# The attention's branch, two streams of 128 x 256 values, is read by its statistics and its addition in the PSUM bank instead of from a copy in SBUF

## The chip, the cores and the metric

The kernel runs on the 8 cores of one Trainium2 chip. Every core runs the same program on 2 of the 16 sequences ("streams" 0 and 1 in the code), each of 256 tokens of 128 features. The time is that of the slowest core, in device microseconds (us). The engines of a core are PE (TensorE, matmuls), DVE (VectorE), ACT (ScalarE) and POOL (GpSimd); SP issues the loads and stores. Each engine works through its own list of instructions in order, and semaphores hold one back until another has done its part.

## The reference

Two transformer layers, each an attention and a mixture of experts, each wrapped in two layer norms without weights:

```python
def _layernorm(x, axis=-1, eps=1e-05):
    m = jnp.mean(x, axis=axis, keepdims=True)
    v = jnp.var(x, axis=axis, keepdims=True)
    return (x - m) / jnp.sqrt(v + eps)

x = x + _layernorm(_L0_attn_ref(_layernorm(x), w_qkv, w_out, b_out))   # softmax attention, 16 heads of 64
x = x + _layernorm(_L0_ffn_ref(_layernorm(x), ...))                    # 8 experts of 256, top 2, and a shared one
x = x + _layernorm(_L1_attn_ref(_layernorm(x), ...))                   # linear attention with gates
x = x + _layernorm(_L1_ffn_ref(_layernorm(x), ...))                    # 16 experts of 64, top 2, and shared ones
```

What an attention or an expert block returns, before it is normalised and added to x, is called its *branch*. The change concerns the branch of the first line, the softmax attention.

## The kernel before, in words

All of a core's data stays in SBUF. A stream is two tiles of 128 tokens by 128 features. Weights and activations are split into a high and a low part, and one product is three matmuls (`product`, L150 to L152).

The program has no loop over stages: every engine's list is written out by hand in one order, in which the softmax attention of stream 1 is interleaved with stream 0's step from attention to experts, and later stream 0's experts with stream 1's step. The eight PSUM banks are given out by a table, `HOMES`, which names the bank of every matmul result. `take` (L416), called before PE writes a result, makes PE wait for the release of whatever was in that bank before.

The attention of a stream goes, pair of heads by pair (g = 0 to 15, eight for each stream; u = 2g and 2g+1 are the heads): queries and keys (`project_qk`, split by ACT in `qk_hi`, L954, and by DVE in `qk_lo`, L1616), scores on PE (`scores`, L473), their row maxima on DVE (`maxima`, L1620), exponentials on ACT (L961), the inverse sums on DVE (`inverse_sums`, L1625), their product on POOL (L1312), a transpose on PE (L492), the sum over values (`mix`, L504) and the output projection. The projected output is brought to SBUF by ACT with its bias (`make_outT`, L995), and PE transposes it back to tokens in rows (`transpose_back`, L523). This is the branch. For stream 0 it lies in bank 7, for stream 1 in bank 0.

Then follows, on DVE but for one step: `take_branch` (L1525) copies the bank to the buffer `y`, 128 x 256, and releases the bank; `stat_rows` (L1490) makes the statistics of each of the two tiles, `stat_means` (L1495) and `stat_vars` (L1499) mean and variance; POOL raises the variance to -1/2 (`inverse_stds`, L1306); `add_branch` (L1530) adds the branch times that factor to x, tile by tile. After it come the statistics of the new x, `make_y` (L1510), PE's `transpose_y` (L448) and the experts.

What is next in the two banks: bank 7 is next written by `scores(12)`, the fifth pair of heads of stream 1 (`("score", 24): 7` in the table); bank 0 is next written by `up_b(5)`, one of the two up projections of group 5 of stream 0's experts (`("b", 5): 0`). Both wait, by `take`, for the semaphore `branch_taken`. The branches of the other blocks are read in their banks already. In the expert stage `prod(m)` (L1801) multiplies the two up projections of group m, which DVE does, `silus(m)` (L1008) is ACT's half, `weigh(m)` (L1825) applies the gates; `chunk_piece` (L1585 on DVE, L1330 on POOL) makes the low part of a piece of the next weights.

Of the kernel before, what the change touches and what calls it, by code (L numbers as in the profile page):

```python
# [30 lines left out]
N = 256  # L31
TT = N // P
# [47 lines left out]
STAT_NO, Y_NO, BACK_NO, TAKE_NO = {}, {}, {}, {}  # L80
# [89 lines left out]
def build(nc, a, out):  # L170
    with ExitStack() as ctx:  # L171
        def sb(name, shape, dt=F32):
            return ctx.enter_context(nc.sbuf_tensor(name, shape, dt))

        def sem(name):
            return ctx.enter_context(nc.semaphore(name))
# [6 lines left out]
        y = sb("y", [P, STREAMS, TT, P])  # L183
# [95 lines left out]
        outT_done, back_done, branch_taken = sem("outT_done"), sem("back_done"), sem("branch_taken")  # L279
# [32 lines left out]
        def home(what, *key):  # L312

            if (what, *key) in HOMES:
                return HOMES[(what, *key)]
            if what == "score":
                return 1 + key[0] % 3
            if what in ("a", "b"):
                return 1 + (2 * key[0] + (what == "b")) % 3
            if what == "v":  # L320
                return 4 + key[1] % 2
            if what == "t":
                return 4 + key[0] % 2
            if what in ("proj", "cross", "state"):
                return (1 if key[0] else 4) + key[-1]
            if what == "cum":
                return 3 if key[0] else 4
            if what == "map":
                return 4 if MOE[key[0]][0] and MAP_NO[key[0]] % 2 else 7
            return {"o": 6, "down": 6, "sum": 7, "oT": 4}.get(what, 0)  # L330

        def at(what, *key):
            return bank[home(what, *key)]

        def tile(v, t):
            return v[:, t * P:(t + 1) * P]
# [7 lines left out]
        def branch_at(stage, n):  # L344
            return at("out", n) if stage == 3 else at("back", stage, n)
# [1127 lines left out]
        def _(dve):  # L1473
            own = Steps(dve, dve_step)

            def stat_rows(stage, n, kind):
                if kind == "branch":
                    if stage == 1:
                        dve.wait_ge(branch_taken, TAKE_NO[stage, n] + 1)
                    elif stage == 3:  # L1480
                        dve.wait_ge(lin_out_done, n + 1)
                    else:
                        dve.wait_ge(back_done, BACK_NO[stage, n] + 1)
                elif stage == 0:
                    dve.wait_ge(x_loaded[n], 16)
                else:
                    x_ready(stage, n)
                for t in range(TT):
                    src = x[:, n, t, :] if kind == "y" else branch_of(stage, n, t)
                    own.done(dve.bn_stats(stats[:, n, t, :], src), "rows", stage, n, kind)  # L1490
# [10 lines left out]
            def x_ready(stage, n):  # L1501

                own.after("x", stage, n)
                if stage != 1:
                    dve.wait_ge(branch_taken, TAKE_NO[stage, n] + 1)

            def make_y(stage, n):
                dve.wait_ge(rstd_ready, STAT_NO[stage, n, "y"] + 1)
# [8 lines left out]
                    .then_inc(yT_lo_ready, 1)  # L1517

            def branch_of(stage, n, t):
                return y[:, n, t, :] if stage == 1 else tile(branch_at(stage, n), t)  # L1520

            def take_branch(n):

                dve.wait_ge(back_done, BACK_NO[1, n] + 1)
                dve.tensor_copy(y[:, n, :, :], at("back", 1, n)[:, 0:N].rearrange("p (t d) -> p t d", t=TT)).then_inc(branch_taken, 1)  # L1525

            def add_branch(stage, n):
                dve.wait_ge(rstd_ready, STAT_NO[stage, n, "branch"] + 1)
                for t in range(TT):
                    ins = dve.scalar_tensor_tensor(out=x[:, n, t, :], in0=branch_of(stage, n, t),  # L1530
                                                   scalar=rstd["branch"][:, n, t:t + 1], in1=x[:, n, t, :],
                                                   op0=ALU.mult, op1=ALU.add)
                    if t < TT - 1 or stage == 1:
                        own.done(ins, "x", stage, n)
                    else:
                        ins.then_inc(branch_taken, 1)
# [11 lines left out]
            def take_shift(n):  # L1548
                own.after("shift", 3, n)
                x_ready(3, n)  # L1550
                for t in range(TT):
                    own.done(dve.tensor_scalar(x[:, n, t, :], x[:, n, t, :], shift[:, n, t:t + 1], None, ALU.subtract), "shifted", n)

            def last_norm(n):
                dve.wait_ge(rstd_ready, STAT_NO[4, n, "branch"] + 1)
                for t in range(TT):
                    ins = dve.tensor_scalar(y[:, n, t, :], branch_of(4, n, t), mean_var["branch"][:, n, t, 0:1],  # L1557
                                            rstd["branch"][:, n, t:t + 1], ALU.subtract, ALU.mult)
                    if t < TT - 1:
                        own.done(ins, "last", n)  # L1560
                ins.then_inc(branch_taken, 1)
# [18 lines left out]
            def chunk_piece(k):  # L1580
                j, r = divmod(k, 3)
                cols = slice(r * PIECE, (r + 1) * PIECE)
                hi, lo = chunk_parts(CHUNKS0 + j)
                dve.wait_ge(chunk_hi_done, CHUNKS0 + j + 1)
                dve.tensor_tensor(lo[:, cols], chunk_raw(CHUNKS0 + j)[:, cols], as32(hi[:, cols]), ALU.subtract)\  # L1585
                    .then_inc(chunk1_lo_done, 1)
# [31 lines left out]
            def maxima(u):  # L1618
                dve.wait_ge(s_done, u // 2 + 1)
                dve.tensor_reduce(neg_max[:, u % 4, :], at("score", u)[:, :].rearrange("p (q k) -> p q k", q=2), AX, ALU.max,  # L1620
                                  negate=True).then_inc(max_done, 1)

            def inverse_sums(u):
                dve.wait_ge(exp_done, u + 1)
                dve.reciprocal(inv_sum[:, u % 4, :], row_sum[:, u % 4, :]).then_inc(inv_done, 1)  # L1625
# [167 lines left out]
            def prod(m):  # L1793
                layer, n, j = MOE[m]
                dve.wait_ge(silu_done, m + 1)
                dve.wait_ge(b_done, m + 1)
                if m >= H_RING:
                    dve.wait_ge(h_lo_done, m - H_RING + 1)
                src = at("b", m)
                if layer == 0:  # L1800
                    ins = dve.tensor_tensor(h[m % H_RING][:, :], src[:, :], silu[m % 2][:, :], ALU.mult)  # L1801
                else:
                    for i, s in enumerate(GROUPS[layer][j]):
                        cols = slice(i * N, (i + 1) * N)
                        ins = dve.scalar_tensor_tensor(out=h[m % H_RING][:, cols], in0=src[:, cols],  # L1805
                                                       scalar=small[:, SMALL["be3"]][:, s:s + 1], in1=silu[m % 2][:, cols],
                                                       op0=ALU.add, op1=ALU.mult)
                ins.then_inc(prod_done, 1)
# [70 lines left out]
            def lin_attend(n, t, i):  # L1879
# [7 lines left out]
                dve.tensor_tensor(by_entry[:, heads, :, :], s, q, ALU.mult).then_inc(qs_done, 1)  # L1887

            stat_rows(0, 0, "y")
            stat_means(0, 0, "y")  # L1890
            stat_vars(0, 0, "y")
# [3 lines left out]
            split_qk(0, 1)  # L1895
            split_v()
            stat_rows(0, 1, "y")
            stat_means(0, 1, "y")
            qk_lo(0)
# [67 lines left out]
            qk_lo(11)  # L1967
            maxima(21)
            inverse_sums(20)
            take_branch(0)  # L1970
            maxima(22)
            inverse_sums(21)
            stat_rows(1, 0, "branch")
            qk_lo(12)
            stat_means(1, 0, "branch")
            stat_vars(1, 0, "branch")
            maxima(23)
            add_branch(1, 0)
            inverse_sums(22)
            maxima(24)  # L1980
# [53 lines left out]
            chunk_piece(3)  # L2034
            chunk_piece(4)
            chunk_piece(5)
            take_branch(1)
            prod(2)
            stat_rows(1, 1, "branch")
            prod(3)  # L2040
# [2 lines left out]
            weigh(1)  # L2043
            chunk_piece(6)
            add_branch(1, 1)
            prod(4)
            stat_rows(1, 1, "y")
# [42 lines left out]
            weigh(13)  # L2090
            prod(14)
            add_branch(2, 0)
            stat_rows(2, 0, "y")
            stat_means(2, 0, "y")
# [227 lines left out]
```

## Time and profile before

| | |
|---|---|
| median of 3 runs | 198.59 us (198.13 to 198.6) |
| the profiled execution, its own time | 198.95 us |
| its span on the slowest core (core 7) | 197.2 us; the other cores 193.7 to 197.1 us |
| outside the span | 1.75 us |
| PE busy | 169.4 us (86%) |
| DVE busy | 148.1 us (75%) |
| ACT busy | 132.4 us (67%) |
| POOL busy | 111.9 us (57%) |

The span runs from the first to the last instruction of the core. A row of the timeline gives start and duration; a duration reaches to the end of the writing, so on every engine the next row may start a little before the one ahead has ended. "x2" merges instructions of one kind. The brackets say how long the engine stood idle before the row, and which instruction ended that. "issue" there is a stop that no semaphore explains. PE's busy time overlaps itself in this way most of all: rows of 0.28 us follow each other every 0.12 us.

### The profile page before, as it was taken

The numbers are of one execution on the slowest core, as the hardware profiler recorded it, in microseconds if no ns is written. First come the engines' busy times: TensorE is split into PE (matmuls) and PEld (weight loads), VectorE is DVE, ScalarE is ACT, GpSimd is POOL, SyncE is SP. The second block draws the span as 40 slices with busy tenths as digits, with TensorE's granted clock in tenths as the row PEclk, the third lists the DMA queues.
The fourth block names the chain that finished last, engine by engine and source line by source line (L and its number), as shares of the span: only waits on it lengthen the run. The fifth ranks groups of instructions, "written<-read, shape, count | busy, mean of one in ns | idle before, by whom it ended". The sixth has DMA issues, their size and how long they took to land. (4 is left out here: it accounts for less than half of the span.)

```text
span 197.2 us, 4115 instructions; the slowest of 8 cores (193.7 to 197.2 us)
## 1 busy us (share of the span) xinstructions
PE 169.4 (86%) x1318; PEld 143.8 (73%) x1318; DVE 148.1 (75%) x444; ACT 132.4 (67%) x339; POOL 111.9 (57%) x148
## 2 busy tenths in 40 slices
PE   0179999999999998999999999997799998775970
PEld 0079877887786885897989999993594987674850
DVE  1278656568556967769998969988778688998973
ACT  2246899999999999999735674750130169984720
POOL 1043464749979996770437698767115145458641
PEclk9999999999999999999999999999999999999996
DMA  5882500300331230312000000000000000000001
GB/s 88 219 313 55 202 7 0 120 3 2 120 125 29 94 120 0 123 38 83 5 0 0 3 0 0 3 0 2 3 0 0 0 3 0 3 0 0 3 2 53
DMA packets 3701, 8.98 MB, mean 46 GB/s; under 512 B 352, under 2 KB 1504, under 8 KB 3680
## 3 DMA queue, kind: packets, MB, share of 16 engines
q1 hardware_dynamic: 3392, 8.39, 14.0%
q10 hardware_dynamic: 288, 0.33, 0.8%
q8 instruction: 11, 0.18, 0.4%
q14 instruction: 10, 0.08, 0.2%
HBM read 8.45 MB, written 0.26 MB: 44 GB/s over the span
## 5 line engine op out<-in xcount | busy, mean ns | idle before, releaser
L1345 POOL TENSOR_TENSOR hw_lo<-h,hw_hi 128x512 fp32r<-128x512 f32 (+1 forms) x28 | 31.4, 1140 | 17.9 <-ACT hw_hi L1022 17.2
L1312 POOL TENSOR_SCALAR probs<-probs,inv_sum 128x256 f32<-128x256 f32 x64 | 29.6, 476 | 12.0 <-DVE inv_sum L1625 11.9
L150 PE MATMUL bank<-yT_hi,up_hi 128*128 128x256 f32 x108 | 31.6, 293 | 0.8 <-DVE x L1530 0.4
L961 ACT ACTIVATE probs<-bank,neg_max 128x256 f32<-128x256 f32 x64 | 31.1, 536 | 1.7 <-DVE neg_max L1620 1.7
L152 PE MATMUL bank<-yT_hi,up_lo 128*128 128x256 f32 x108 | 30.2, 279 | 0.0
L151 PE MATMUL bank<-yT_lo,up_hi 128*128 128x256 f32 x108 | 30.2, 279 | 0.0
L1620 DVE TENSOR_REDUCE neg_max<-bank 128x2 f32<-128x512 f32 x32 | 21.3, 681 | 4.9 <-PE bank L473 4.9
L1022 ACT ACTIVATE hw_hi<-h 128x512 fp32r<-128x512 f32 (+1 forms) x28 | 17.0, 615 | 8.0 <-DVE h L1825 3.3
L150 PEld LDWEIGHTS bank<-yT_hi,up_hi 128*128 128x128 f32 x108 | 20.5, 189 | 1.5 <-DVE x L1530 0.6
L975 ACT ACTIVATE pT<-bank 128x512 f32<-128x512 f32 x32 | 20.2, 662 | 0.4 <-PE bank L492 0.4
L151 PEld LDWEIGHTS bank<-yT_lo,up_hi 128*128 128x128 f32 x108 | 20.4, 189 | 0.0
L152 PEld LDWEIGHTS bank<-yT_hi,up_lo 128*128 128x128 f32 x108 | 20.3, 188 | 0.0
L492 PE MATMUL bank<-const,probs 128*128 128x128 f32 x128 | 19.5, 278 | 0.0
L1825 DVE TENSOR_TENSOR h<-bank,h 128x512 f32<-128x512 f32 x24 | 16.2, 686 | 3.2 <-PE bank L576 2.5
L961 ACT ACTIVATION_READ_ACCUMULATOR probs<-bank,neg_max 128x1 f32 x64 | 17.2, 270 | 0.0
L504 PE MATMUL bank<-pT,values 128*64 128x256 f32 x128 | 16.9, 390 | 0.2 <-issue 0.2
L492 PEld LDWEIGHTS bank<-const,probs 128*128 128x128 f32 x128 | 14.3, 141 | 3.5 <-issue 1.9
L150 PE MATMUL bank<-hw_hi,down_hi 128*128 128x256 f32 x54 | 15.8, 292 | 0.7 <-DVE h L1805 0.3
L1008 ACT ACTIVATE silu<-bank 128x512 f32<-128x512 f32 x18 | 10.7, 594 | 6.8 <-DVE h L1801 5.2
L152 PE MATMUL bank<-hw_hi,down_lo 128*128 128x256 f32 x54 | 15.2, 282 | 0.0
L151 PE MATMUL bank<-hw_lo,down_hi 128*128 128x256 f32 x54 | 15.2, 281 | 0.0
L918 ACT ACTIVATE yT_hi<-bank 128x256 fp32r<-128x256 f32 x8 | 3.1, 390 | 17.0 <-PE bank L448 17.0
(207 smaller groups left out, 505.8 us busy)
## 6 DMA issues: line engine op xcount, KB each, us to landing
raw<-in_w SPq DMA_DIRECT2D x9, 576.0 KB, 3.8
raw<-in_w_qkv SPq DMA_DIRECT2D x3, 256.0 KB, 8.4
raw<-in_w_qkv SPq DMA_DIRECT2D x1, 512.0 KB, 8.5
raw<-in_w_out SPq DMA_DIRECT2D x1, 512.0 KB, 9.3
small<-in_small SPq DMA_DIRECT2D x1, 431.0 KB, 9.7
const<-in_const SPq DMA_DIRECT2D x1, 269.0 KB, 9.4
x<-in_x SPq DMA_DIRECT2D x2, 128.0 KB, 6.5
raw<-in_w_qkv ACTq DMA_DIRECT2D x1, 256.0 KB, 6.0
```

What stands on the lines that cost most here:

```text
L150: pe.matmul(out, wh, xh, start=start, stop=False)
L151: pe.matmul(out, wh, xl, start=False, stop=False)
L152: return pe.matmul(out, wl, xh, start=False, stop=stop)
L492: ins = pe.transpose(b[:, j * N + q * P:j * N + (q + 1) * P], probs[:, u % 4, q * N + j * P:q * N + (j + 1) * P], ident)
L504: ins = pe.matmul(b[DH * head:DH * head + DH, 0:N], v, pT[:, (2 * g + head) % 4, j * N:(j + 1) * N], start=(j == 0), stop=(j == 1))
L961: ins = act.activation(probs[:, u % 4, q * N:(q + 1) * N], at("score", u)[:, q * N:(q + 1) * N], ACT.Exp, bias=neg_max[:, u % 4, q:q + 1], ...
L975: act.activation(pT[:, u % 4, :], at("t", u)[:, :], ACT.Copy).then_inc(t_read, 1)
L1022: act.activation(h_w[m % W_RING][0][:, 0:w], h[m % H_RING][:, 0:w], ACT.Copy).then_inc(h_hi_done, 1)
L1312: ins = pool.tensor_scalar(v, v, inv_sum[:, u % 4, q:q + 1], 1.0, ALU.mult, ALU.mult)
L1345: pool.tensor_tensor(h_w[m % W_RING][1][:, cols], h[m % H_RING][:, cols], as32(h_w[m % W_RING][0][:, cols]), ALU.subtract)\
L1620: dve.tensor_reduce(neg_max[:, u % 4, :], at("score", u)[:, :].rearrange("p (q k) -> p q k", q=2), AX, ALU.max, negate=True).then_inc(max_ ...
L1825: dve.tensor_tensor(v, g, v, ALU.mult).then_inc(h_done, 1)
```

## The change

`take_branch` goes, with its two calls. `stat_rows` waits for the transposed branch itself (`back_done`) and reads it in the bank; `add_branch` reads the bank too, and it is now the second tile's addition that raises `branch_taken`, and so releases the bank. `x_ready`, which the statistics of the new x call, waits for that semaphore besides. `HOMES`, the order of the other instructions and everything on the other engines stay.

```diff
--- before.py
+++ after.py
@@ -1475,9 +1475,7 @@
 
             def stat_rows(stage, n, kind):
                 if kind == "branch":
-                    if stage == 1:
-                        dve.wait_ge(branch_taken, TAKE_NO[stage, n] + 1)
-                    elif stage == 3:
+                    if stage == 3:
                         dve.wait_ge(lin_out_done, n + 1)
                     else:
                         dve.wait_ge(back_done, BACK_NO[stage, n] + 1)
@@ -1501,8 +1499,7 @@
             def x_ready(stage, n):
 
                 own.after("x", stage, n)
-                if stage != 1:
-                    dve.wait_ge(branch_taken, TAKE_NO[stage, n] + 1)
+                dve.wait_ge(branch_taken, TAKE_NO[stage, n] + 1)
 
             def make_y(stage, n):
                 dve.wait_ge(rstd_ready, STAT_NO[stage, n, "y"] + 1)
@@ -1517,12 +1514,7 @@
                     .then_inc(yT_lo_ready, 1)
 
             def branch_of(stage, n, t):
-                return y[:, n, t, :] if stage == 1 else tile(branch_at(stage, n), t)
-
-            def take_branch(n):
-
-                dve.wait_ge(back_done, BACK_NO[1, n] + 1)
-                dve.tensor_copy(y[:, n, :, :], at("back", 1, n)[:, 0:N].rearrange("p (t d) -> p t d", t=TT)).then_inc(branch_taken, 1)
+                return tile(branch_at(stage, n), t)
 
             def add_branch(stage, n):
                 dve.wait_ge(rstd_ready, STAT_NO[stage, n, "branch"] + 1)
@@ -1530,7 +1522,7 @@
                     ins = dve.scalar_tensor_tensor(out=x[:, n, t, :], in0=branch_of(stage, n, t),
                                                    scalar=rstd["branch"][:, n, t:t + 1], in1=x[:, n, t, :],
                                                    op0=ALU.mult, op1=ALU.add)
-                    if t < TT - 1 or stage == 1:
+                    if t < TT - 1:
                         own.done(ins, "x", stage, n)
                     else:
                         ins.then_inc(branch_taken, 1)
@@ -1967,7 +1959,6 @@
             qk_lo(11)
             maxima(21)
             inverse_sums(20)
-            take_branch(0)
             maxima(22)
             inverse_sums(21)
             stat_rows(1, 0, "branch")
@@ -2034,7 +2025,6 @@
             chunk_piece(3)
             chunk_piece(4)
             chunk_piece(5)
-            take_branch(1)
             prod(2)
             stat_rows(1, 1, "branch")
             prod(3)
```

The first place, on DVE, stream 0's branch (bank7). Before (L1525 is the copy, L1490 the statistics, L1616 `qk_lo(12)`, L1530 the addition):

```order
L1625 RECIPROCAL inv_sum<-row_sum 128x2 [waits exp_done]
L1525 COPY y<-bank7 128x256 [waits back_done]
L1620 TENSOR_REDUCE neg_max<-bank0 128x2 [waits s_done]
L1625 RECIPROCAL inv_sum<-row_sum 128x2 [waits exp_done]
L1490 BN_STATS stats<-y 128x6 [waits branch_taken]
L1616 TENSOR_TENSOR qk0_lo<-bank1,qk0_hi 128x512 [waits qk_hi_done]
L1495 BN_AGGR mean_var_branch<-stats 128x2 [waits dve_step]
L1499 TENSOR_SCALAR var_eps<-mean_var_branch 128x2 [waits dve_step]
L1620 TENSOR_REDUCE neg_max<-bank2 128x2 [waits s_done]
L1530 SCALAR_TENSOR_TENSOR x<-y,rstd_branch,x 128x128 [waits rstd_ready]
```

And now (line numbers are those of the changed file: L1488 statistics, L1608 `qk_lo(12)`, L1522 addition):

```order
L1617 RECIPROCAL inv_sum<-row_sum 128x2 [waits exp_done]
L1612 TENSOR_REDUCE neg_max<-bank0 128x2 [waits s_done]
L1617 RECIPROCAL inv_sum<-row_sum 128x2 [waits exp_done]
L1488 BN_STATS stats<-bank7 128x6 [waits back_done]
L1608 TENSOR_TENSOR qk0_lo<-bank1,qk0_hi 128x512 [waits qk_hi_done]
L1493 BN_AGGR mean_var_branch<-stats 128x2 [waits dve_step]
L1497 TENSOR_SCALAR var_eps<-mean_var_branch 128x2 [waits dve_step]
L1612 TENSOR_REDUCE neg_max<-bank2 128x2 [waits s_done]
L1522 SCALAR_TENSOR_TENSOR x<-bank7,rstd_branch,x 128x128 [waits rstd_ready]
```

The copy is gone, and the statistics stand where they stood, with the wait that the copy had.

PE's list at the first place, the same in both kernels (L523 writes the branch, the L473 rows on bank7 and bank6 are `scores(12)`):

```order
L473 MATMUL bank2<-qk1_hi,qk1_lo 128x256
L523 MATMUL bank7<-const,outT0 128x128 [waits outT_done]
L492 MATMUL bank3<-const,probs 128x128 [waits t_read,probs_ready]
L504 MATMUL bank5<-pT,values1 64x256 [waits exp_done,v_read,t_read]
L492 MATMUL bank4<-const,probs 128x128 [waits exp_done,probs_ready]
L473 MATMUL bank7<-qk0_hi 128x256 [waits branch_taken,t_read,qk_lo_done,qk_hi_done]
L473 MATMUL bank6<-qk0_hi 128x256
```

Nothing moved here; `scores(12)` waited for `branch_taken` before too. What raises that semaphore is another instruction.

The second place, on DVE, stream 1's branch (bank0). Before (h2, h3 are `prod(2)` and `prod(3)`, h1<-bank6 is `weigh(1)`, down1_lo a `chunk_piece`):

```order
L1525 COPY y<-bank0 128x256 [waits back_done]
L1801 TENSOR_TENSOR h2<-bank4,silu0 128x512 [waits b_done,silu_done]
L1490 BN_STATS stats<-y 128x6 [waits branch_taken]
L1801 TENSOR_TENSOR h3<-bank3,silu1 128x512 [waits b_done,silu_done]
L1495 BN_AGGR mean_var_branch<-stats 128x2 [waits dve_step]
L1499 TENSOR_SCALAR var_eps<-mean_var_branch 128x2 [waits dve_step]
L1825 TENSOR_TENSOR h1<-bank6,h1 128x512 [waits map_done,prod_done]
L1585 TENSOR_TENSOR down1_lo<-raw,down1_hi 128x384 [waits chunk_hi_done]
L1530 SCALAR_TENSOR_TENSOR x<-y,rstd_branch,x 128x128 [waits rstd_ready]
```

And now:

```order
L1793 TENSOR_TENSOR h2<-bank4,silu0 128x512 [waits b_done,silu_done]
L1488 BN_STATS stats<-bank0 128x6 [waits back_done]
L1793 TENSOR_TENSOR h3<-bank3,silu1 128x512 [waits b_done,silu_done]
L1493 BN_AGGR mean_var_branch<-stats 128x2 [waits dve_step]
L1497 TENSOR_SCALAR var_eps<-mean_var_branch 128x2 [waits dve_step]
L1817 TENSOR_TENSOR h1<-bank6,h1 128x512 [waits map_done,prod_done]
L1577 TENSOR_TENSOR down1_lo<-raw,down1_hi 128x384 [waits chunk_hi_done]
L1522 SCALAR_TENSOR_TENSOR x<-bank0,rstd_branch,x 128x128 [waits rstd_ready]
```

Here too the copy alone is gone, and the rows up to the addition follow in the old order.

PE's list at the second place, the same in both (L523 writes the branch; then up projections of groups 4, 3, 5, 6, 4 and 5; the row on bank0 is `up_b(5)`, the last one the first of the down projections):

```order
L523 MATMUL bank0<-const,outT1 128x128 [waits silu_done,outT_done]
L150 MATMUL bank2<-yT0_hi,up00_hi 128x256 [waits o_lo_done]
L150 MATMUL bank3<-yT0_hi,up01_hi 128x256 [waits chunk0_lo_done,gT_lo_ready]
L150 MATMUL bank5<-yT0_hi,up00_hi 128x256 [waits silu_done]
L150 MATMUL bank4<-yT0_hi,up00_hi 128x256 [waits prod_done]
L150 MATMUL bank1<-yT0_hi,up01_hi 128x256 [waits silu_done]
L150 MATMUL bank0<-yT0_hi,up01_hi 128x256 [waits branch_taken]
L150 MATMUL bank6<-hw0_hi,down0_hi 128x256 [waits h_done,chunk0_lo_done,h_lo_done,h_hi_done]
```

The order stands; `up_b(5)` waits for the same semaphore, which the second addition (L1522) now raises in place of the copy (L1525).

## Rows read from the trace of the kernel before

**Rows 1.** The core's busy time by stage; us, then PE, PEld, DVE, ACT, POOL, PEclk

```profile
60.00:64.00 4.00, 3.83 (x40) 2.66 (x36) 2.98 (x10) 4.00 (x13) 3.68 (x7) 1.00 0.20 32
64.00:78.00 14.00, 13.80 (x117) 10.66 (x115) 10.99 (x29) 14.00 (x42) 12.48 (x20) 1.00 0.23 76
```

**Rows 2.** Timeline of PE, first place: start us, us, engine, line, out<-in

```profile
60.46 0.44 PE L523 MATMUL bank<-const,outT 128*128 128x128 f32 x2
...
63.10 0.39 PE L473 MATMUL bank<-qk_hi 64*128 64x256 f32 x2 [0.17 <-issue]
...
65.40 0.28 PE L152 MATMUL bank<-yT_hi,wk_lo 128*128 128x256 f32 x1
```

**Rows 3.** Timeline of DVE, first place, same columns; in brackets the idle before

```profile
60.93 0.42 DVE L1525 COPY y<-bank 128x256 f32<-128x256 f32 x1 [1.00 <-PE bank L523]
...
61.27 0.68 DVE L1620 TENSOR_REDUCE neg_max<-bank 128x2 f32<-128x512 f32 x1
...
62.33 0.67 DVE L1616 TENSOR_TENSOR qk_lo<-bank,qk_hi 128x512 fp32r<-128x512 f32 x1
...
63.19 0.17 DVE L1499 TENSOR_SCALAR var_eps<-mean_var_branch 128x2 f32<-128x2 f32 x1
...
64.17 0.61 DVE L1530 SCALAR_TENSOR_TENSOR x<-y,rstd_branch,x 128x128 f32<-128x128 f32 x2 [0.23 <-POOL rstd_branch L1306]
```

**Rows 4.** Timeline of ACT, first place

```profile
61.26 0.73 ACT L954 ACTIVATE qk_hi<-bank 128x512 fp32r<-128x512 f32 x1
...
65.72 0.61 ACT L954 ACTIVATE qk_hi<-bank 128x512 fp32r<-128x512 f32 x1
```

**Rows 5.** Timeline of POOL, first place

```profile
62.19 0.93 POOL L1312 TENSOR_SCALAR probs<-probs,inv_sum 128x256 f32<-128x256 f32 x2
...
63.44 0.70 POOL L1306 TENSOR_TENSOR rstd_branch<-var_eps,const 128x2 f32<-128x2 f32 x1 [0.32 <-DVE var_eps L1499]
```

**Rows 6.** Instructions of L1490 and L1530: ns min/median/max, first and last start

```profile
L1490 DVE BATCH_NORM_STATS2 stats<-bank x12: 275/284/302, 118.8 to 191.9; 128x6 f32<-128x128 f32 x12
...
L1490 DVE BATCH_NORM_STATS2 stats<-y x4: 273/278/286, 61.9 to 95.4; 128x6 f32<-128x128 f32 x4
...
L1530 DVE SCALAR_TENSOR_TENSOR x<-bank,rstd_branch,x x8: 341/344/351, 121.8 to 160.1; 128x128 f32<-128x128 f32 x8
...
L1530 DVE SCALAR_TENSOR_TENSOR x<-y,rstd_branch,x x4: 345/346/352, 64.2 to 98.2; 128x128 f32<-128x128 f32 x4
```

**Rows 7.** Timeline of PE, second place

```profile
93.59 0.38 PE L523 MATMUL bank<-const,outT 128*128 128x128 f32 x2
...
95.11 0.28 PE L152 MATMUL bank<-yT_hi,up_lo 128*128 128x256 f32 x1
...
97.35 0.28 PE L150 MATMUL bank<-yT_hi,up_hi 128*128 128x256 f32 x1
...
100.83 0.28 PE L152 MATMUL bank<-yT_hi,up_lo 128*128 128x256 f32 x1
...
101.48 0.44 PE L448 MATMUL bank<-const,y 128*128 128x128 f32 x2 [0.38 <-DVE y L1510]
```

**Rows 8.** Timeline of DVE, second place

```profile
94.22 0.43 DVE L1525 COPY y<-bank 128x256 f32<-128x256 f32 x1
...
95.55 0.68 DVE L1801 TENSOR_TENSOR h<-bank,silu 128x512 f32<-128x512 f32 x1
...
96.42 0.17 DVE L1499 TENSOR_SCALAR var_eps<-mean_var_branch 128x2 f32<-128x2 f32 x1
...
96.86 0.69 DVE L1825 TENSOR_TENSOR h<-bank,h 128x512 f32<-128x512 f32 x1 [0.27 <-issue]
...
97.93 0.61 DVE L1530 SCALAR_TENSOR_TENSOR x<-y,rstd_branch,x 128x128 f32<-128x128 f32 x2
```

**Rows 9.** Timeline of POOL, second place

```profile
96.67 0.70 POOL L1306 TENSOR_TENSOR rstd_branch<-var_eps,const 128x2 f32<-128x2 f32 x1 [1.30 <-DVE var_eps L1499]
```

**Rows 10.** Timeline of ACT, second place

```profile
95.34 0.60 ACT L1008 ACTIVATE silu<-bank 128x512 f32<-128x512 f32 x1 [0.86 <-DVE h L1801]
```

## The prediction

> **What bounds the kernel now.** I read the page first, then the windows by stage, then the timelines of PE, DVE, ACT and POOL around the two copies, since the change touches two places only. In the windows the reader is to see that around the first place PE has hardly an idle moment (13.80 of 14.00 us from 64 to 78 us) and ACT none (14.00 of 14.00), at a granted clock of 1.00, which is the higher of its two levels, 2.4 GHz; DVE has 3.0 us to spare [rows 1]. So time given back to DVE is worth nothing there by itself, and a moment in which PE stands still is made up nowhere near. In the timelines the reader is to look for the instruction that next needs the branch's bank, and how long after the copy it comes.
>
> **The change, part by part.** Removed: two copies. The row gives 0.42 us, but the next DVE row starts 0.34 us after the copy, and 0.34 is what DVE gets back each time [rows 3, 8]. Moved: the release of the bank, from the end of the copy to the end of the second addition. Changed: four reads per stream (two statistics, two additions) now come from a bank. Other blocks do this already: the statistics take 284 ns from a bank and 278 from y, the additions 344 and 346 [rows 6]. I take nothing for it.
>
> One rule bears on that last step: the Trainium skill, "Perfetto Trace Analysis", section "Optimizing Scalar/DVE Operations", gives a DVE instruction about 60 ns of access overhead on SBUF and about 125 on PSUM. By its figures the four reads would hold each bank an estimated 0.26 us longer. The medians of this trace, 6 ns up and 2 ns down, do not show that, and the measurement decides.
>
> *First place, bank 7.* In the trace the branch is written from 60.46 to 60.90, copied from 60.93 to 61.35, and `scores(12)`, which wants the bank, starts at 63.10 [rows 2, 3]. It then starts on another release: `qk_lo(12)`, 62.33 + 0.67 = 63.00, and 0.10 from there to PE [rows 2, 3]. The bank had been free for 1.75 us. From now on the addition releases it. Before, that ended at 64.17 + 0.61 = 64.78 [rows 3]. How much earlier is it without the copy?
> - The maximum and the inverse sums behind the copy move up by 0.34 us or more, and the statistics with them. `qk_lo(12)` needs ACT's high part, which lands at 61.26 + 0.73 = 61.99, so it starts at about 62.02, 0.31 us before its 62.33 [rows 3, 4].
> - The variance row then ends at 63.19 + 0.17 - 0.31 = 63.05. But POOL is busy with the probabilities until 62.19 + 0.93 = 63.12 and follows its list in order, so the power starts at 63.13, not 0.31 earlier than its 63.44, and ends at 63.83 [rows 3, 5].
> - The addition started 0.03 us after the power; it runs from 63.86 to 64.47 [rows 3, 5]. With 0.10 to PE, `scores(12)` starts at 64.57 in place of 63.10: 1.47 us late.
>
> If the earlier start were lost somewhere on DVE, it would be 64.88, 1.78 us late; earlier than 63.13 the power cannot start while POOL's list stands, so I see little room below 1.4. I take 1.47.
>
> What stands behind the waiting scores on PE is the whole rest of its list: the value projection, `project_qk(13)`, two transposes, `mix(9)`. ACT gets its high part of pair 13 out of this: `project_qk(13)` ends at 65.40 + 0.28 = 65.68 and ACT starts on it at 65.72, already waiting for it [rows 2, 4]. So ACT stands too, for the same 1.47 us, and it is the other engine with no time to spare [rows 1]. With both late by the same amount, what PE waits for on ACT later is late with it, and I expect the whole rest of the program to be shifted.
>
> *Second place, bank 0.* The branch is written from 93.59, the copy runs at 94.22, and `up_b(5)`, which wants the bank, starts at 97.35, right behind PE's row before [rows 7, 8]. The addition ended at 97.93 + 0.61 = 98.54 [rows 8]. Without the copy `prod(2)` is 0.34 us earlier, but `prod(3)`, two rows on, needs `up_b(3)`, which ends at 95.11 + 0.28 = 95.39; it starts at 95.42 instead of 95.55, and only 0.13 of the 0.34 stays [rows 7, 8]. The variance, at 96.42, the power, 0.70 us at 96.67, and the addition follow 0.13 earlier [rows 8, 9]: the bank is free at 98.41, and PE starts at 98.51, 1.16 us late. Ahead of `weigh(1)` DVE stopped for 0.27 us for no reason that the profile shows [rows 8]; if this stop falls away, it is 0.89.
>
> Not all of this is lost. PE works on from 97.35 to 100.83 + 0.12 = 100.95 without a stop, and then waits until 101.48 for y, 0.53 us [rows 7]. That y gets no later, so the wait is used up first: 1.16 - 0.53 = 0.63, or 0.36 without the stop, or 98.64 - 97.35 - 0.53 = 0.76 if DVE gains nothing. I take 0.5, the middle of the first two.
>
> *Sum.* 1.47 + 0.5 = about +1.95 us. Of the copies' 0.68 us on DVE, 0.31 and 0.13 are in these numbers already. The profiled execution took 198.95 us (a span of 197.2 and 1.75 around it) and becomes 200.9; it was 0.36 above the median of the runs, 198.59, to which I carry the difference: **200.5 us**. With the bounds of both places (1.4 + 0.36 to 1.78 + 0.76) that is 200.35 to 201.15, and 0.3 for the measurement to each side gives 200.0 to 201.4. Differences of 0.3% (0.6 us) or less can't be told from none here.
>
> **The rivals.**
> - *Only part of the wait reaches the end.* PE's 0.17 us stop at 63.10 and later small waits shrink, or the second wait is hidden whole by work that is not due [rows 2, 7]. Without the second, 198.59 + 1.47 = 200.1; with 0.5 of the first taken up as well, 199.5. For it: in the expert stage DVE and ACT wait for each other, and ACT's `silus` stood 0.86 us for DVE [rows 10], so PE may not be what sets that stage. Against: whatever PE might wait for comes out of ACT, which is late too.
> - *All is taken up later*: 198.6, no change. This needs 2 us of PE's waits after 64 us whose releaser does not itself hang on PE's scores, and rows 1 and 2 show none near.
> - *Faster.* One mechanism: DVE, not PE, paces the stretch from the branch to the experts. ACT's 0.86 us wait for DVE's h says so for the second place [rows 10]. Then every 0.34 us taken off DVE's list ahead of `prod(2)` comes back in full, at both places: 198.59 - 0.68 = 197.9. It decides only if both additions end before PE asks for the bank, that is 1.47 and 1.16 us earlier than I work out. Against it: POOL's busy time until 63.12 alone forbids that at the first place [rows 5]. The Trainium skill, "VectorE: DVE Perf Modes", section "Rules for kernel authors", sides with this rival: it says of chained DVE operations to keep their number down. The rows on the bank's next use are what makes me give it little.
> - *Worse than the sum.* The late scores push ACT's list into stream 0's step to the experts, and the 0.53 us of slack at the second place is no longer there: 1.78 + 1.29 = 3.07, so 201.7.
>
> That the copies are gone and nothing else has moved is seen in the order of the instructions, so I give no chance to a change that does nothing.
>
> **How the numbers follow.** The forecast, 200.0 to 201.4, gets 0.62; a part of the wait, 199.2 to 200.0, 0.17; no change 0.12; faster 0.06; worse 0.03. Slower by over 0.3% is the forecast, the part and the worse case: 0.82; within 0.3% 0.12; faster 0.06. The range from 199.0 to 201.4 holds the forecast and the part, 0.79, and a little of "no change".
>
> **What would show it.** Right: `scores(12)` stands some 1.5 us before its first row, released by DVE's addition into x, where 0.17 us of "issue" stood; ACT has a stop of about 1.5 us ahead of its high part of pair 13; `up_b(5)` stands about 1 us, released by the addition, and the 0.38 us wait of the transposes of y is gone; POOL's power at the first place comes straight behind the probabilities. Wrong: the additions end before PE asks, so that no such wait appears; statistics or additions from a bank take clearly more than 284 and 344 ns; the stops are there, but the stretch from `scores(12)` to the end is shorter than before by as much, so that the time stays. If the first stop is there and the total moves by under 0.6 us, the shift of the whole rest is the step that failed.

## The result, and the profile after

| | before | after |
|---|---|---|
| median of 4 runs | 198.56 us (198.13 to 198.6) | 202.12 us (201.29 to 202.52) |
| ratio, with its 95% interval | | 1.0165 (1.0138 to 1.0193) |
| the profiled execution | 198.95 us | 202.4 us |
| its slowest core | 197.2 us (core 7) | 200.6 us (core 5) |
| mean granted clock, core by core | 0.980 to 0.992 | 0.973 to 0.981 |

The changed kernel is slower by 1.65%, 3.3 us. The forecast was 200.5 us and the range ended at 201.4: the sign was right, the size too small by 40%. In one execution each of two kernels below (`e1_first`, `e2_second`) the cores of one die ran at a mean clock of 0.81 to 0.84 and the time was over 215 us; medians and ratios here leave these two out. The profile's page begins:

```profile
span 200.6 us, 4115 instructions; the slowest of 8 cores (196.9 to 200.6 us)
...
PE 170.5 (85%) x1318; PEld 145.0 (72%) x1318; DVE 147.2 (73%) x442; ACT 132.1 (66%) x339; POOL 111.7 (56%) x148
```

PE's busy time is 1.1 us longer than the 169.4 of before, for the same 1318 matmuls. Some of the matmuls themselves have become longer.

The first place, PE on core 5 (start us, us, engine, line, operands; in brackets the idle before). It answers to [rows 2]:

```profile
58.92 0.44 PE L523 MATMUL bank<-const,outT 128*128 128x128 f32 x2
...
63.31 0.58 PE L473 MATMUL bank<-qk_hi 64*128 64x256 f32 x2 [1.91 <-DVE x L1522]
...
63.65 0.46 PE L473 MATMUL bank<-qk_lo,qk_hi 64*128 64x256 f32 x2
...
66.33 0.41 PE L150 MATMUL bank<-yT_hi,wq_hi 128*128 128x256 f32 x1
...
69.21 0.38 PE L473 MATMUL bank<-qk_hi 64*128 64x256 f32 x2
```

From the transposes that write the branch to `scores(12)` there are now 63.31 - 58.92 = 4.39 us, where 63.10 - 60.46 = 2.64 stood [rows 2]: 1.75 us more. The stop is there and DVE's addition ends it, as forecast. But look at the rows behind. The first row of the scores now lasts 0.58 us where it lasted 0.39 [rows 2], and the second starts 0.34 us behind it and lasts 0.46. The queries of pair 13 are projected at 66.33 only. The windows of the same core say why (us, then the busy time of PE, PEld, DVE, ACT and POOL, then the granted clock, where 1.00 is 2.4 GHz; the last two columns are of the DMA), to be held against [rows 1]:

```profile
60.00:63.00 3.00, 1.40 (x12) 0.70 (x8) 2.70 (x11) 3.00 (x8) 2.30 (x4) 1.00 0.28 78
...
63.00:67.00 4.00, 3.69 (x20) 3.21 (x21) 1.80 (x6) 1.35 (x5) 3.84 (x5) 0.57 0.24 93
...
67.00:78.00 11.00, 11.00 (x98) 8.39 (x96) 6.32 (x20) 10.57 (x31) 6.67 (x13) 1.00 0.17 54
...
97.00:101.00 4.00, 3.24 (x28) 3.04 (x28) 3.76 (x14) 3.16 (x6) 2.06 (x3) 1.00 0.01 2
```

In the 4 us that hold the late scores the clock is 0.57: for most of them PE ran at its lower level, 1.2 GHz, not 2.4. Before the stop and from 67 us on it is 1.00. The second place, with its shorter stop, shows no fall (97 to 101 us).

Six other cores show the fall too, not all of them at once. Core 3 resumes at 63.02 us and works for 1.4 us at the full clock before it falls:

```profile
63.00:64.40 1.40, 1.38 (x14) 1.22 (x15) 0.36 (x1) 1.03 (x5) 1.40 (x3) 1.00 0.40 150
64.40:67.80 3.40, 3.40 (x17) 3.17 (x15) 2.06 (x6) 1.36 (x4) 2.17 (x3) 0.51 0.10 14
```

On each of the seven cores PE then spends some 3.4 us at the lower level (on core 5 from 63.31 to about 66.75).

One core of the same execution shows the same stop without the fall. This is PE on core 4, and the window with its scores:

```profile
58.30 0.44 PE L523 MATMUL bank<-const,outT 128*128 128x128 f32 x2
...
62.67 0.39 PE L473 MATMUL bank<-qk_hi 64*128 64x256 f32 x2 [1.90 <-DVE x L1522]
...
62.87 0.31 PE L473 MATMUL bank<-qk_lo,qk_hi 64*128 64x256 f32 x2
...
67.07 0.39 PE L473 MATMUL bank<-qk_hi 64*128 64x256 f32 x2
...
62.00:66.00 4.00, 3.33 (x29) 2.98 (x29) 2.25 (x8) 2.39 (x8) 3.65 (x5) 1.00 0.29 116
```

Here the stop is 1.90 us too, but the scores' rows last 0.39 and 0.31, 0.20 apart, the clock is 1.00, and `scores(13)` follows 67.07 - 58.30 = 8.77 us behind the transposes, where core 5 needs 69.21 - 58.92 = 10.29. Before it was 7.04. So the wait cost 1.7 us on both cores, and on core 5 the clock 1.5 us on top.

DVE, POOL and ACT at the first place on core 5, which answer to [rows 3], [rows 5] and [rows 4]:

```profile
60.52 0.69 DVE L1608 TENSOR_TENSOR qk_lo<-bank,qk_hi 128x512 fp32r<-128x512 f32 x1
...
61.40 0.22 DVE L1497 TENSOR_SCALAR var_eps<-mean_var_branch 128x2 f32<-128x2 f32 x1
...
62.44 0.61 DVE L1522 SCALAR_TENSOR_TENSOR x<-bank,rstd_branch,x 128x128 f32<-128x128 f32 x2 [0.23 <-POOL rstd_branch L1306]
...
65.00 1.29 DVE L1612 TENSOR_REDUCE neg_max<-bank 128x2 f32<-128x512 f32 x2 [1.88 <-PE bank L473]
```

```profile
60.67 0.93 POOL L1312 TENSOR_SCALAR probs<-probs,inv_sum 128x256 f32<-128x256 f32 x2
...
61.71 0.70 POOL L1306 TENSOR_TENSOR rstd_branch<-var_eps,const 128x2 f32<-128x2 f32 x1
```

```profile
67.43 0.60 ACT L954 ACTIVATE qk_hi<-bank 128x512 fp32r<-128x512 f32 x1 [3.09 <-PE bank L152]
```

POOL's power comes 0.11 us behind the probabilities. ACT stands for 3.09 us ahead of pair 13's high part, not the 1.5 expected, and DVE's next maxima wait 1.88 us for the scores: both stand behind PE. On core 4, where the clock did not fall, ACT's stop is near the one expected:

```profile
65.29 0.60 ACT L954 ACTIVATE qk_hi<-bank 128x512 fp32r<-128x512 f32 x1 [1.61 <-PE bank L152]
```

The second place, PE and DVE on core 5, which answer to [rows 7, 8]:

```profile
95.33 0.38 PE L523 MATMUL bank<-const,outT 128*128 128x128 f32 x2
...
99.90 0.38 PE L150 MATMUL bank<-yT_hi,up_hi 128*128 128x256 f32 x1 [0.76 <-DVE x L1522]
...
103.65 0.38 PE L448 MATMUL bank<-const,y 128*128 128x128 f32 x2
```

```profile
98.09 0.17 DVE L1497 TENSOR_SCALAR var_eps<-mean_var_branch 128x2 f32<-128x2 f32 x1
...
98.17 0.69 DVE L1817 TENSOR_TENSOR h<-bank,h 128x512 f32<-128x512 f32 x1
...
99.24 0.61 DVE L1522 SCALAR_TENSOR_TENSOR x<-bank,rstd_branch,x 128x128 f32<-128x128 f32 x2
```

`up_b(5)` follows the transposes by 4.57 us where it was 3.76 [rows 7], 0.81 late; the transposes of y by 8.32 where it was 7.89, 0.43 late, and their wait is gone. Ahead of `weigh(1)` DVE no longer stops.

Last, the statistics and the additions over the whole run (ns min/median/max), against [rows 6]:

```profile
L1488 DVE BATCH_NORM_STATS2 stats<-x x16: 274/280/296, 3.7 to 162.8; 128x6 f32<-128x128 f32 x16
...
L1488 DVE BATCH_NORM_STATS2 stats<-bank x16: 275/281/302, 60.1 to 195.3; 128x6 f32<-128x128 f32 x16
...
L1522 DVE SCALAR_TENSOR_TENSOR x<-bank,rstd_branch,x x12: 340/344/352, 62.4 to 162.1; 128x128 f32<-128x128 f32 x12
```

All of them on banks: 281 and 344 ns, as before.

### The profile page after: what moved, and what is told of

It reads as the page before. It is cut to its first block and busy times, and to the rows that moved or that the text cites. A ratio compares the mean times of both kernels' runs of the same rounds, so it can differ in the third digit from the quotient of the medians.

```text
span 200.6 us, 4115 instructions; the slowest of 8 cores (196.9 to 200.6 us)
## 1 busy us (share of the span) xinstructions
PE 170.5 (85%) x1318; PEld 145.0 (72%) x1318; DVE 147.2 (73%) x442; ACT 132.1 (66%) x339; POOL 111.7 (56%) x148
## 2 busy tenths in 40 slices
DMA packets 3701, 8.98 MB, mean 45 GB/s; under 512 B 352, under 2 KB 1504, under 8 KB 3680
## 5 line engine op out<-in xcount | busy, mean ns | idle before, releaser
L150 PE MATMUL bank<-yT_hi,up_hi 128*128 128x256 f32 x108 | 32.1, 297 | 1.5 <-DVE x L1522 1.1
L961 ACT ACTIVATE probs<-bank,neg_max 128x256 f32<-128x256 f32 x64 | 32.4, 584 | 1.0 <-DVE neg_max L1612 1.0
L975 ACT ACTIVATE pT<-bank 128x512 f32<-128x512 f32 x32 | 21.1, 700 | 0.4 <-PE bank L492 0.4
L961 ACT ACTIVATION_READ_ACCUMULATOR probs<-bank,neg_max 128x1 f32 x64 | 20.1, 318 | 0.0
L954 ACT ACTIVATE qk_hi<-bank 128x512 fp32r<-128x512 f32 x16 | 11.2, 702 | 5.8 <-PE bank L152 5.8
```

Source lines behind the costliest of these rows:

```text
L150: pe.matmul(out, wh, xh, start=start, stop=False)
L961: ins = act.activation(probs[:, u % 4, q * N:(q + 1) * N], at("score", u)[:, q * N:(q + 1) * N], ACT.Exp, bias=neg_max[:, u % 4, q:q + 1], ...
L975: act.activation(pT[:, u % 4, :], at("t", u)[:, :], ACT.Copy).then_inc(t_read, 1)
```

## The experiments

To compare kernels I take five stretches on PE on each of the 8 cores of the profiled execution: A, from the start of the transposes that write stream 0's branch to the first row of `scores(12)`; B, from the same start to `scores(13)`; C, to the transposes that write stream 1's branch; D, from there to stream 1's transposes of y; E, from there to the end of the span. All are differences of starts in timelines like those above, in us; "6 cores: ..." splits the cores where they fall in two groups. The kernel before was run again beside the others: its median is 198.56 us beside the first four experiments and 198.65 beside the last four.

| kernel | A | B | C | D | E |
|---|---|---|---|---|---|
| before | 2.64 to 2.65 | 7.04 to 7.05 | 33.08 to 33.21 | 7.86 to 7.89 | 95.00 to 96.97 |
| after | 4.35 to 4.40 | 1 core: 8.77; 7: 10.29 to 10.38 | 34.83; 36.10 to 36.41 | 8.30 to 8.34 | 94.87 to 96.95 |
| e1_first | 4.35 to 4.40 | 6 cores: 8.75 to 8.80; 2: 10.30 to 10.37 | 34.82 to 34.90; 36.10 to 36.18 | 7.86 to 7.89 | 95.54 to 97.03 |
| e2_second | 2.64 to 2.65 | 7.04 | 33.09 to 33.21 | 8.30 to 8.37 | 95.53 to 96.82 |
| e3_copy_late | 4.59 to 4.60 | 1 core: 8.98; 7: 10.38 to 10.58 | 35.09; 36.36 to 36.55 | 8.34 to 8.41 | 95.55 to 96.96 |
| e4_busy | 4.35 to 4.39 | 8.74 to 8.80 | 34.81 to 34.90 | 8.32 to 8.37 | 95.59 to 96.98 |
| e5_banks | 2.40 to 2.41 | 6.85 to 6.87 | 33.12 to 33.17 | 7.45 to 7.49 | 95.57 to 96.91 |
| e6_gates_busy | 2.64 to 2.65 | 7.04 to 7.05 | 33.08 to 33.21 | 7.86 to 7.89 | 95.52 to 95.78 |
| e7_banks_busy | 2.40 to 2.41 | 6.82 to 6.90 | 33.08 to 33.22 | 7.47 to 7.49 | 95.63 to 95.91 |
| e8_order | 4.35 to 4.39 | 7.89 to 7.93 | 33.66 to 33.75 | 7.44 to 7.48 | 95.60 to 97.04 |

Every core's mean granted clock is known for each run, also where no trace was taken. It falls into three groups, about 0.99, 0.98 and 0.975, as none, one or two stretches of 3.4 us at half the clock would give (each is 0.009 of a span of 197 us). The second such stretch lies at the last gates, which come below; between 15 and 170 us the traces show every core of every kernel at 1.00 except behind the first stop. Of the cores of all runs compared, those below 0.9775 were 11 of 32 after, and none of 280 before.

Two theories were set against each other. A: the banks' late release makes PE stand, and PE's clock falls behind the first stop; the two waits and the clock make the time. B: the reads in the bank, four for each stream, cost it, and the clock is beside the point.

**One place at a time.** In the first kernel only stream 0's branch is read in its bank, in the second only stream 1's; the other stream keeps its copy and early release.

```diff
 # e1_first (e2_second has "n != 1" and "n == 1", and leaves out take_branch(1))
-                    if stage == 1:
+                    if stage == 1 and n != 0:
                         dve.wait_ge(branch_taken, TAKE_NO[stage, n] + 1)
...
-                if stage != 1:
+                if stage != 1 or n == 0:
...
-                return y[:, n, t, :] if stage == 1 else tile(branch_at(stage, n), t)
+                return y[:, n, t, :] if stage == 1 and n != 0 else tile(branch_at(stage, n), t)
...
-                    if t < TT - 1 or stage == 1:
+                    if t < TT - 1 or (stage == 1 and n != 0):
...
-            take_branch(0)
```

> Only stream 0's branch is read in its bank; stream 1 keeps the copy. Theory A (waits and clock: in the changed kernel scores(12) starts 1.75 us later behind the transposed branch than before, after that wait PE works at the lower granted clock for some 3 us, which costs about 1.3 us more, and the second place costs 0.43): 1.75 + 1.3 = 3.05 us slower than before, 201.6 us, with the granted clock near 0.5 for 3 us behind scores(12) on most cores. Theory B (the reads in the bank cost the time, the same at each place, and the clock is beside the point): half of the 3.3 us, 200.2 us. The recorded sum without a clock term: 198.6 + 1.5 = 200.1 us.

Measured: ratio 1.0119 (1.0094 to 1.0144), so 2.4 us slower, median 200.87 us. The place is the one that costs, but 3.05 was too much: in the profiled execution the clock fell on two cores only. (Over the four executions compared, 9 of 32 mean clocks are below 0.9775, so the others had more of such cores.) The same window, 63 to 67 us, on core 2 and then on core 4 of this kernel:

```profile
63.00:67.00 4.00, 4.00 (x21) 3.43 (x21) 2.69 (x10) 2.19 (x5) 2.38 (x4) 0.57 0.21 41
```

```profile
63.00:67.00 4.00, 3.69 (x33) 3.22 (x35) 2.25 (x7) 2.40 (x8) 3.86 (x5) 1.00 0.21 80
```

Same program, same stop of PE (1.93 and 1.90 us); on one core the clock fell to 0.57, on the other it stayed at 1.00. The counts of matmuls, 21 and 33, are not of the same work, since core 2 had resumed at 61.61 us and core 4 at 63.31; stretch B is, and splits accordingly, 10.37 against 8.76, and the 1.3 us that separate the groups are still there at C. The price of the clock is thus drawn core by core and execution by execution, and the time is that of the slowest core.

> Only stream 1's branch is read in its bank; stream 0 keeps the copy. Theory A: the wait of up_b(5) alone, +0.43 us at the transposes of y, no fall of the clock there since PE's stop is only about 0.8 us: 199.0 us, up_b(5) some 0.8 us later behind the transposed branch. Theory B: half of the 3.3 us, 200.2 us.

Measured: ratio 1.0024 (1.0013 to 1.0035), 0.5 us slower, median 199.12 us, no fall at this place on any core, D longer by 0.4 to 0.5 us. As theory A has it. The two places together, 2.4 + 0.5 = 2.9 us, agree with the change's 3.3 (2.7 to 3.8 by its interval).

**The late release without the reads.** The copies stay and are what is read; only the release of the banks moves to the additions.

```diff
                     if stage == 1:
-                        dve.wait_ge(branch_taken, TAKE_NO[stage, n] + 1)
+                        own.after("copied", n)
...
-                dve.tensor_copy(y[:, n, :, :], ...).then_inc(branch_taken, 1)
+                own.done(dve.tensor_copy(y[:, n, :, :], ...), "copied", n)
...
-                    if t < TT - 1 or stage == 1:
+                    if t < TT - 1:
                         own.done(ins, "x", stage, n)
```

> The copies stay and are what the statistics and the additions read, but the banks are released only by the additions. Theory A: as slow as the changed kernel or up to 0.6 us slower, since the copies' time on DVE is back: 201.8 to 202.7 us, the same stop and the same fall of the clock. Theory B: nothing is read in a bank but by the copy, so as before: 198.3 to 199.2 us.

Measured: ratio 1.0198 (1.0175 to 1.0221), 3.9 us slower than before, median 202.6 us. With every read of before back in SBUF it is, by its median, the slowest of all, and the clock fell on seven of its eight cores. Theory B falls. Stretch A is 4.59, 0.2 us above the changed kernel's: that is what the missing copy gave. PE's first row of the scores and DVE's addition on core 0:

```profile
63.77 0.39 PE L473 MATMUL bank<-qk_hi 64*128 64x256 f32 x2 [2.12 <-ACT pT L975]
...
62.90 0.61 DVE L1530 SCALAR_TENSOR_TENSOR x<-y,rstd_branch,x 128x128 f32<-128x128 f32 x2 [0.23 <-POOL rstd_branch L1306]
```

The profile names another releaser here, an ACT row that ended last, but the addition ends at 63.51 and PE starts 0.26 us behind it, just as in the changed kernel (63.05 and 63.31).

**The wait without the clock's fall.** The changed kernel, with PE kept busy in its stop by 14 matmuls that nobody reads.

```diff
+                for _ in range(count):
+                    pe.matmul(bank[b][:, 0:N], wq[0][:, 0, :], yT[1][0][:, :], start=True, stop=True)
...
             transpose_probs(19)
+            keep_busy("score", 25, count=14)
             scores(12)
```

> The changed kernel, with 14 matmuls of 128x256 whose result nobody reads ahead of scores(12), in the bank of its other head: PE is busy for about 1.65 of the 1.9 us in which it stood. The wait for the bank stays. Theory A: the granted clock stays at 1.00, its 1.3 us go, the waits stay: 198.56 + 1.75 + 0.43 = 200.7 us. If the clock's price is not of the stop (theory B): 201.9 us or more, as the changed kernel.

Measured: ratio 1.0134 (1.0094 to 1.0174), 2.7 us slower than before, median 201.29 us. The interval is wide and holds the 2.2 us that theory A asks for; the end's time alone would not tell it from the changed kernel. The trace does. PE on core 3, and the window with the scores:

```profile
61.23 1.89 PE L482 MATMUL bank<-yT_hi,wq_hi 128*128 128x256 f32 x14
...
63.38 0.39 PE L473 MATMUL bank<-qk_hi 64*128 64x256 f32 x2 [0.26 <-DVE x L1530]
...
63.58 0.31 PE L473 MATMUL bank<-qk_lo,qk_hi 64*128 64x256 f32 x2
...
63.00:67.00 4.00, 3.74 (x33) 3.17 (x33) 2.25 (x7) 2.40 (x8) 3.85 (x5) 1.00 0.23 94
```

PE now idles for 0.26 us ahead of the scores, which are released by the same addition at the same distance (A is 4.35 to 4.39). Their rows last 0.39 and 0.31 again, the clock is 1.00, and B is 8.74 to 8.80 on all eight cores. No core of any run was below 0.98 in its mean, against 16 of 32 in the changed kernel. So what brought the clock down was PE's stop and not the wait's cause.

**The reads without the waits.** The changed kernel; three results change banks, so that nobody needs the branch's bank before the addition is done.

```diff
-("score", 24): 7
+("score", 24): 3
-("t", 20): 3
+("t", 20): 7
-("b", 5): 0
+("b", 5): 2
```

> The changed kernel with three results in other banks: head 24 of scores(12) in bank 3, the transposed head 20 in bank 7, up_b(5) in bank 2. Each then has another tenant before it, which is released in time, and no instruction waits for the additions into x before they are due. Theory A (waits and clock): both stops and the fall of the clock behind the first are gone, scores(12) is back at 2.64 us behind the transposed branch; with 0.68 us less on DVE, 198.2 to 198.7 us, as before or a little faster. Theory B (the reads in the bank cost it): 200 us or more, since every read of the changed kernel is still made.

Measured: ratio 0.998 (0.9953 to 1.0007), median 198.22 us; not told apart from before. All reads of the change are in it. PE comes to the scores (core 3) without a stop:

```profile
61.56 0.39 PE L473 MATMUL bank<-qk_hi 64*128 64x256 f32 x2
```

A is 2.41, 0.24 us under before, and D 7.46, 0.4 under: this is what the copies had cost DVE. The first gain is gone by C, as one expects where PE and ACT have no time to spare [rows 1].

**The same stop elsewhere.** Stretch E of the kernel before differs by 2 us from core to core. In its trace core 5, which was at 0.980, shows this at the last gates (the row and a window):

```profile
177.36 0.66 PE L547 MATMUL bank<-const,gate_b 128*128 128x128 f32 x2 [2.23 <-DVE gate_b L1703]
...
175.00:180.00 5.00, 2.77 (x13) 2.31 (x12) 3.66 (x6) 2.16 (x6) 4.44 (x6) 0.74 0.00 0
```

PE stood 2.23 us, the transposes behind took 0.66 us, and the clock was 0.74 over the window. Seven cores of this trace stand 2.21 to 2.23 us there, and the clock fell on four of them; core 4 stands 1.63 us and shows no fall. Behind stops of 1.24 to 1.29 us, some 7 us earlier on every core, it stayed at 1.00 on all eight. The next kernel is the one before with matmuls that nobody reads in this wait.

```diff
-                pe.wait_ge(gate_ready, k + 1)
                 b = take("gT", layer, n, until=[(gT_lo_ready, k + 1)])
+                for _ in range(18 if k == 3 else 0):
+                    pe.matmul(b[:, 0:N], up_w[1][0][0][:, 0, :], yT[1][0][:, :], start=True, stop=True)
+                pe.wait_ge(gate_ready, k + 1)
```

> The kernel before, with 18 matmuls of 128x256 whose result nobody reads in PE's wait of 2.2 us ahead of the last transposes of gates, in the bank that these write next. In the trace of before four of eight cores show a lower granted clock behind that wait and need 1.2 us more for the rest. Theory A (a stop of PE of some 2 us brings the clock down on some cores in some executions, and the slowest core is one of them): no core below 0.985 in its mean clock, 197.3 to 197.8 us. If the clock's falls have nothing to do with the stop ahead of them: 198.6 us, with the same share of cores at 0.98.

Measured: ratio 0.9956 (0.9935 to 0.9976), median 197.55 us: faster than before, by 0.9 us. PE on its slowest core, and the window:

```profile
176.52 2.20 PE L546 MATMUL bank<-yT_hi,up_hi 128*128 128x256 f32 x18
...
178.97 0.44 PE L549 MATMUL bank<-const,gate_b 128*128 128x128 f32 x2 [0.24 <-DVE gate_b L1705]
...
175.00:180.00 5.00, 4.59 (x37) 4.16 (x37) 4.53 (x13) 2.33 (x7) 3.81 (x4) 1.00 0.01 3
```

The 18 matmuls fill the wait, the transposes take 0.44 us, the clock is 1.00. E is 95.52 to 95.78 on all cores, and none of the 96 mean clocks of its runs is below 0.987, where 163 of 280 of before lie under 0.9865.

**Both.** The banks of the one before last and the matmuls of the last.

> Both of the above: the changed kernel with the three other banks and the 18 matmuls at the last gates. Theory A: no clock falls and no wait for the branch's banks, 197.0 to 197.7 us, faster than both kernels. Theory B: 199 us or more.

Measured: ratio 0.9955 (0.9934 to 0.9977), median 197.38 us. This is the fastest of all by its median, and it beats both kernels; but it cannot be told from the kernel before with the matmuls alone. Leaving out the copies is worth nothing that shows.

**The wait filled with work that is due.** The changed kernel, with `scores(12)` two places later, and `up_b(5)` in bank 2.

```diff
-            scores(12)
             project_v(1, 2)
             project_qk(13)
+            scores(12)
```

> The changed kernel with scores(12) two places later on PE, behind the value projection and project_qk(13), which need no bank of the branch, and up_b(5) in bank 2. Bank 7 is still released by the addition only. Theory A: the stop ahead of scores(12) is filled with 1.4 us of work that was due anyway; 0.3 to 0.5 us of it are left, too short for the clock: 198.7 to 199.2 us. Theory B: 200 us or more.

Measured: ratio 1.0019 (0.9999 to 1.0039), median 198.99 us. A is as late as in the changed kernel, 4.35 to 4.39, yet B is 7.9 and C 0.6 us above before, and the clock stays up; D gives 0.4 back. A late release hurts in so far as PE has nothing else to do.

## Why the prediction was wrong

- *What bounds the kernel.* Right: PE and ACT had no time to spare at the first place, and what DVE got back was worth nothing there (stretch C of the kernel with other banks).
- *The reads.* Right: nothing, by the medians of the changed kernel and by the kernel that makes them all without the waits. The rule cited from the Trainium skill, "Perfetto Trace Analysis", section "Optimizing Scalar/DVE Operations", would have made the instructions on banks longer; 281 against 280 ns for the statistics does not show it in these durations.
- *First place, the wait.* Right in its mechanism, 1.75 us for 1.47, inside the bound of 1.78. Taken to the time scale of before (1.54 us more, by the transposes' start), the variance ended at 63.16 instead of 63.05, the addition at 64.59 instead of 64.47, and PE started 0.26 us behind it where I had taken 0.10 from another release.
- *"I expect the whole rest of the program to be shifted."* This is the step that failed. The rest was not only shifted: on seven of eight cores it ran at half the clock for 3.4 us, some of them at once and some up to 1.5 us after PE had resumed. The sum has no term for PE's clock. I had read it off a window on core 7 where it was 1.00 [rows 1], and took it for given behind a stop that this trace did not have there. The trace of before held the warning: mean clocks of 0.980 to 0.992 on its cores, and core 5's 0.74 behind its stop of 2.23 us. The missing term is 1.5 us at B and 1.3 at C on a core where the clock falls, nothing on the others. The two waits as measured, 1.75 and 0.43 us, would without it have given 198.59 + 2.18 = 200.8 us, inside the range.
- *Second place.* Right: 0.43 us for 0.5. The addition came 0.4 us earlier behind the transposes than before, since the 0.27 us stop fell away; the wait for y was used up as worked out.
- *ACT.* It stood 3.09 us in place of 1.5 on core 5: the wait, and then the slow matmuls that it waited for. Without the fall, on core 4, it was 1.61.
- *The rivals.* "Worse than the sum", 201.7 us with a chance of 0.03, came nearest in its number, for another reason than the one given. "Faster" was wrong: DVE's time did come back at the second place (0.4 us in D, with other banks), but not at the first.

On the slowest cores of the two profiled executions the difference adds up: -1.54 us to the transposes of stream 0's branch, +3.28 in C (of it 1.75 the wait), +0.43 in D, +1.23 in E, together +3.4. The first and the last of these are not of the change: they differ as much between the cores of one kernel, the last by the fall of the clock at the gates.

The Trainium skill, "Perfetto Trace Analysis", section "Matmul Optimizations", says that the matmul engine scales its power with its use and that matmuls should therefore run back to back in batches. The traces with and without the unread matmuls in the two stops agree: 1.00 against 0.57 and against 0.74.

Open is what decides on which cores the clock falls: behind the same first stop it fell on seven in one execution and on two in another, and behind the gates' stop in the kernel before on four of seven. The fall comes at once on some cores and on others only after PE has been back at work for 1 to 2 us (core 2 of `e1_first`: it resumed at 61.61 and fell at 63.3), so the length of the stop alone does not settle it.

## What to carry to other kernels

A copy out of PSUM buys the bank's early release, and its price is the work that it costs; before taking it out, look up in the bank table who writes there next and how many steps the new release has before it. If nobody needed the bank in that time, reading in place cost nothing that shows here; where PE did, it stood. Stops of PE of 1.9 and 2.2 us cost more than their length on the cores where the clock fell, so read the granted clock behind such stops on every core, and fill them, with work that is due or with matmuls that nobody reads.

## What the runs showed of the hardware that I had not expected

Behind a stop of 1.9 us PE fell to 1.2 GHz for about 3.4 us on seven of eight cores in one execution, and on two of eight in another with the same stop; it then returned to 2.4. On core 5 it fell as PE resumed, on core 3 after 1.4 us of work at the full clock. Behind stops of 0.68 to 0.76 us (the second place) and of 1.24 to 1.29 us (the kernel before) it did not fall on any core. Fourteen matmuls in the stop kept the clock at 1.00 on all eight cores. With eighteen in the stop at the last gates none of 96 mean clocks was under 0.987, and the kernel of before became 0.4% faster.
